# A four-layer graph network on one core: the last product of half the node blocks moved to the last layer, gathers before scatters, two bank pairs for the third layer's edges, softmax stages reordered

## Chip, cores and metric

One core of a Trainium2 chip. The time is device microseconds of one execution of the whole program. TensorE is PE, VectorE DVE, ScalarE ACT, GpSimd POOL, SyncE SP.

## What is computed

The graph has 100,000 nodes with 128 features and 25,000 edges sorted by target. Four layers follow each other, each `x = x + layer(relu(layernorm(x)))`:

```
L0: e = leaky(q[dst] . k[src]) by head; softmax over a node's edges; sum of v[src] * alpha; + h @ Wres.T
L1: out = segment_sum(xw[src] * (edge_attr @ edge_w), dst) + b
L2: h = layernorm(h) * g + b; attention by head with segment max and sum; pooled maximum; gate = sigmoid(...);
    h2 = layernorm((elu(att) * gate) @ W_hr + b_hr + h); out = elu(h2 @ W_si + b_si) + h2
L3: gcn: out = relu(segment_sum(norm * (x @ W)[row], col) + b), self loops included
```

Most nodes have no incoming edge. For such a node each layer is a chain of row operations alone. So the kernel computes all nodes as if they had none ("node blocks") and, beside them, the 25,088 (padded) edges by groups, whose last edge of each target holds that target's true row. The rows of targets are scattered over the output at the end.

## The kernel before, in words

98 node blocks of 1024 nodes (128 partitions x 8 rows) and 49 edge groups of 512 edges (128 x 4). The stages run one after the other, with a barrier between them, each a software pipeline over 49 groups and mostly 49 node blocks:

- setup: weights, masks, index tables (0 to 47 us)
- first layer's edges, with the first layer's work on node blocks 0 to 48 (`NodeNorms`, to 654)
- softmax weights "s0" (`softmax_weights`, L1301; to 731)
- the first layer's second pass, which aggregates, with node blocks 49 to 97 (`NodeNorms`; to 1310)
- second layer's edges, with all that is left of node blocks 0 to 48 (`NodeOuts`, L891; to 2214)
- third layer's edges (L1817), with all that is left of node blocks 49 to 97 (`NodeOuts` "l2n"; to 3077)
- softmax weights "s2" (to 3134)
- the third layer's second pass (to 3507)
- the last layer's edges (L2229; to the end)

Each engine runs its own list. `pipeline` (L90) makes one from a dictionary of steps: `AT` gives each step a begin in units of a group; its whole part is the delay in groups, its fraction the place in the engine's order within one turn. Engines meet through semaphores alone. Four lanes (`U`) give four buffers for most tiles.

In `NodeOuts` a block takes these steps: load n2 (`O_LOADN`, L955) and x (`O_LOADX`), multiply by the gain (L1039), add rows (L1107), layer norm (statistics L537, ACT's rough root L665, DVE's refinement L674, rows L987), transpose, scale, product with `wsi` (L1056), elu, transpose back (L1076), add x (L1122, L1128), the next layer norm (`O_NORM3`, stored to `t_n3` by `O_ST3`), and then the last layer for these nodes: transpose (`turn_3`), relu (`relu_3`, L1007), product with `w3` (L1056), output sum (`form_out`, L1136), store to `out` (`O_STO`, L971). The product takes two bias matmuls (L1054) and 8 fp32 products, shown as 16 matmuls.

The third layer's edge group: DVE copies two columns of indices (L1977, L607), POOL gathers 8 x 128 rows (`gather`, L614), PE transposes them (`TURN`, L1947) into banks 6 and 7, ACT scales (`GAIN`, L1910), PE multiplies (`FEAT`), ACT copies ft (`FS`, L1918; stored by `STF`), DVE forms the head products (`PROD`, L1984), PE multiplies for the pool and e (`EP`), ACT copies e (L1925) and the pool, DVE scans the pooled maximum (`PM`, L1994), PE forms the gate's logits (`GATE`), ACT copies them (`LOGIT`, L1932). All products of a group use banks 6 and 7, and the next group's transposes wait for the logits' copy:

```
                    wait(pe, ep_copied, at - 1)
                    wait(pe, logit_ready, at - 1)
```

Banks 0 to 5 belong to the node blocks (two each for h, y and the last product).

The last layer's group: load own rows, x3 rows and the mask (SP), gather 4 x 128 rows (POOL), 8 transposes (L2316, L2317), relu (L2302), segmented sum (L2341), total (L2345), product with `w3` (L2323), scale and bias (L2353), relu and sum (L2360), scatter 4 x 128 rows to `out` (L620). POOL's list has a group's gathers and, some groups behind, another group's scatters in each turn.

`softmax_weights` runs over 128 partitions x 1568 edges (8 heads x 16 slices): DVE scans the maximum twice and the sum twice, takes `reciprocal` (L1465) and multiplies; ACT takes the two exponentials; in "s0" the logits are first scaled by the product of two roots, which go through DRAM (`roots_lin`) to come back spread by head (16 loads at L1366).

The trace cuts the tiles' names: `l_xin` is the xin of any layer, `s_e` the e of either softmax stage, `t_n` is `t_n2` or `t_n3`.

## Time and profile before

| | us |
|---|---|
| median of three runs | 4075.9 |
| lowest, highest | 4067.3, 4080.4 |
| the profiled execution, its own time | 4057.0 |
| its span, first to last instruction | 4055.3 |

| engine | busy us | share of the span |
|---|---|---|
| PE | 2925.0 | 72% |
| DVE | 3159.2 | 78% |
| ACT | 2684.5 | 66% |
| POOL | 2442.0 | 60% |

The shares are means over stages with different bounds, so they say little by themselves. A busy time counts instructions, not the issue of a DMA or a wait. The granted TensorE clock is a fraction of 2.4 GHz: 0.50 is 1.2 GHz, and a mean between 0.50 and 1.00 mixes stretches at either. The DMA share is the mean busy share of 16 DMA engines.

### The profile page before, as it was taken

What the parts mean: (1) busy time and instruction counts of PE and PEld (TensorE: products, weight loads), DVE (VectorE), ACT (ScalarE), POOL (GpSimd) and SP (SyncE); (2) the same over time, 40 slices, a digit from 0 to 9 for tenths busy, and PEclk for the clock granted to TensorE, in tenths of its full rate; (3) what the DMA queues carried; (4) which work ended last, traced back from release to release, by engine and by line L of the source; (5) the groups of instructions that cost most, each with busy time, mean ns of one, the idle gap of its engine ahead of it and who ended that gap; (6) DMA issues with size and microseconds to landing.
All of it is one profiled execution on the core that took longest, in us unless ns stands there. A gap on an engine that the chain in (4) does not pass through costs nothing. (4 is left out here: it accounts for less than half of the span.)

```text
span 4055.3 us, 61747 instructions
## 1 busy us (share of the span) xinstructions
PE 2925.0 (72%) x15479; PEld 1966.6 (48%) x15479; DVE 3159.2 (78%) x7435; ACT 2684.5 (66%) x6291; POOL 2442.0 (60%) x2371
## 2 busy tenths in 40 slices
PE   3777773588786788888886888888882999633333
PEld 2444441456564555655654555555551677423232
DVE  5999996799997899999996677777775899533333
ACT  3888983588886787878785788888882687400000
POOL 4777771677776666666663544454440444577777
PEclk9999996788877899999998999999996899755555
DMA  4777774799886456656654566666663777533332
GB/s 125 244 251 241 250 241 132 213 279 282 289 284 214 153 195 199 193 187 197 204 187 146 172 203 204 204 204 204 204 202 118 237 270 266 177 116 121 116 114 81
DMA packets 375619, 803.03 MB, mean 198 GB/s; under 512 B 94711, under 2 KB 99432, under 8 KB 375472
## 3 DMA queue, kind: packets, MB, share of 16 engines
q1 hardware_dynamic: 315288, 712.03, 51.5%
q0 software_dynamic: 56448, 88.63, 8.8%
q10 hardware_dynamic: 3768, 1.08, 0.1%
q8 instruction: 44, 0.72, 0.1%
q14 instruction: 71, 0.58, 0.0%
HBM read 448.43 MB, written 356.25 MB: 198 GB/s over the span
## 5 line engine op out<-in xcount | busy, mean ns | idle before, releaser
L614 POOL DMA_INDIRECT l_xin<-t_n,l_index x588 | 622.5, 1059 | 493.7 <-DVE l_index L607 261.3
L614 POOL DMA_INDIRECT l_xin<-in_x_dram,l_index x392 | 450.9, 1150 | 168.8 <-issue 109.6
L2302 ACT ACTIVATE l_hT<-ps 128x1024 f32<-128x1024 f32 x49 | 50.2, 1024 | 484.3 <-PE ps L2317 484.3
L614 POOL DMA_INDIRECT l_xin<-t_x,l_index x196 | 213.0, 1087 | 205.7 <-DVE l_index L607 159.3
L1534 POOL DMA_INDIRECT row_map<-edge_row,scat_i x196 | 210.5, 1074 | 173.7 <-POOLq L81 106.3
L565 POOL TENSOR_TENSOR l2b_small<-l2b_small,half 128x4 f32<-128x4 f32 x98 | 98.6, 1006 | 299.0 <-DVE l2b_small L553 299.0
L1539 POOL DMA_INDIRECT smap_i<-row_map,src_i x196 | 219.0, 1118 | 71.6 <-issue 65.7
L620 POOL DMA_INDIRECT out_dram<-l_res,l_index x196 | 205.7, 1050 | 64.2 <-issue 56.4
L2316 PE MATMUL ps<-ident,l_xin 128*128 128x128 f32 x196 | 84.6, 431 | 186.3 <-DMA l_xin<-t_n,l_index 186.3
L2323 PE MATMUL ps<-w,l_total 128*128 128x128 f32 x392 | 100.8, 438 | 162.5 <-DVE l_total L2345 162.5
L2341 DVE TENSOR_TENSOR_SCAN l_agg<-l_same,l_agg,l_hT 128x512 f32<-128x512 f32 x48 | 61.6, 1284 | 196.2 <-ACT l_hT L2302 196.2
L565 POOL TENSOR_TENSOR l1n_small<-l1n_small,half 128x8 f32<-128x8 f32 x98 | 169.0, 1724 | 29.2 <-DVE l1n_small L553 27.7
L779 ACT ACTIVATE l0n_n<-l0n_u,l0n_small 128x128 f32<-128x128 f32 x392 | 156.0, 480 | 35.3 <-DVE l0n_small L683 35.2
L987 ACT ACTIVATE l2n_nh<-l2n_u,l2n_small 128x128 f32<-128x128 f32 x392 | 155.9, 481 | 32.9 <-DVE l2n_small L683 32.9
L2323 PEld LDWEIGHTS ps<-w,l_total 128*128 128x128 f32 x392 | 86.4, 325 | 182.1 <-DVE l_total L2345 182.1
L779 ACT ACTIVATE l0m_n<-l0m_x,l0m_small 128x128 f32<-128x128 f32 x392 | 156.0, 480 | 27.6 <-DVE l0m_small L683 27.6
L779 ACT ACTIVATE l0n_n<-l0n_x,l0n_small 128x128 f32<-128x128 f32 x392 | 155.5, 481 | 4.3 <-DVE l0n_small L683 4.3
L987 ACT ACTIVATE l2n_n<-l2n_x,l2n_small 128x128 f32<-128x128 f32 x392 | 155.5, 478 | 3.9 <-DVE l2n_small L683 3.9
L779 ACT ACTIVATE l0m_n<-l0m_u,l0m_small 128x128 f32<-128x128 f32 x392 | 155.4, 481 | 0.0
L537 DVE BATCH_NORM_STATS2 l0m_st<-l0m_x 128x6 f32<-128x256 f32 x392 | 139.4, 418 | 16.3 <-DMA l0m_x<-in_x_dram 14.8
L987 ACT ACTIVATE l1n_nh<-l1n_u,l1n_small 128x128 f32<-128x128 f32 x343 | 137.0, 480 | 15.7 <-POOL l1n_small L571 15.7
L1039 POOL TENSOR_TENSOR l1n_u<-l1n_n,g1rows 128x1024 f32<-128x1024 f32 x49 | 115.4, 2354 | 52.4 <-DMA l1n_n<-t_n 52.2
(389 smaller groups left out, 10005.0 us busy)
## 6 DMA issues: line engine op xcount, KB each, us to landing
l0n_x<-in_x_dram SPq DMA_DIRECT2D x49, 512.0 KB, 5.4
hd_e<-l_hT SPq DMA_DIRECT2D x98, 256.0 KB, 2.0
t_x<-l0n_x SPq DMA_DIRECT2D x49, 512.0 KB
t_n<-l0n_n SPq DMA_DIRECT2D x49, 512.0 KB
l0m_x<-in_x_dram SPq DMA_DIRECT2D x49, 512.0 KB, 7.4
t_x<-l0m_x SPq DMA_DIRECT2D x49, 512.0 KB
t_n<-l0m_n SPq DMA_DIRECT2D x49, 512.0 KB
l1n_n<-t_n SPq DMA_DIRECT2D x49, 512.0 KB
```

The source lines that it names most:

```text
L537: ins = v.bn_stats(st[:, k, :], src[:, 2 * k:2 * k + 2, :].rearrange("p t c -> p c t"))
L565: g.tensor_tensor(sm[:, RSTD, t], sm[:, VAR, t], half[:, t], ALU.pow).then_inc(link, 1)
L614: g.indirect_dma_start(out=dst[:, w, :], out_offset=None, in_=table, in_offset=bass.IndirectOffsetOnAxis(ap=index[:, w:w + 1], axis=0), bo ...
L620: g.indirect_dma_start(out=table, out_offset=bass.IndirectOffsetOnAxis(ap=index[:, w:w + 1], axis=0), in_=src[:, w, :], in_offset=None, bo ...
L779: ins = act.activation(dst[h % 2][:, t, :], src[h][:, t, :], ACT.Identity, scale=sm[:, RSTD, t:t + 1], bias=sm[:, NB, t:t + 1])
L987: ins = act.activation(dst[h % 2][:, t, :], src[h][:, t, :], ACT.Identity, scale=sm[:, RSTD, t:t + 1], bias=sm[:, NB, t:t + 1])
L1039: eng.tensor_tensor(self.u[h][:, :, :], self.n2[h % self.n2_depth][:, :, :], wide(g1rows), ALU.mult).then_inc(self.gain_ready, 1)
L1534: g.indirect_dma_start(out=row_map, out_offset=bass.IndirectOffsetOnAxis(ap=scat_i[:, t:t + 1], axis=0), in_=edge_row[:, t:t + 1], in_offs ...
L1539: g.indirect_dma_start(out=smap_i[:, t:t + 1], out_offset=None, in_=row_map, in_offset=bass.IndirectOffsetOnAxis(ap=src_i[:, t:t + 1], axi ...
L2316: pe.transpose(etile(h, 0, w), xin[h][:, w, :], ident[:, :])
L2323: ins = pe.matmul(etile(h, 0, w), total[h][:, w * C:(w + 1) * C], w3[:, :], start=True, stop=True)
L2341: v.tensor_tensor_scan(agg[h][:, :], same[h][:, :], hT[h][:, 0, :], last_of(agg, h, g), ALU.mult, ALU.add).then_inc(agg_done, 1)
```

## The change

1. The last product of node blocks 49 to 97 (transposes, relu, product, output sum) leaves the third layer (`NodeOuts(..., product=False)`). There x3 is stored to a new scratch tensor `t_x3`; n3 was stored already.
2. The last layer has these 49 blocks as a second stream on banks 4 to 7: load n3 and x3, transpose, relu, product, sum, store. Its edges use banks 0 to 3 in two pairs. The indices are read from the tables themselves, without copies. All 49 groups' results stay in SBUF (`res`). POOL issues all gathers, waits for the node blocks' stores, then issues all scatters. A new helper writes the lists out in full, without a loop.
3. The third layer's edges use two bank pairs, 4 and 5, 6 and 7, in turns (its y stays in 2 and 3). e and the gate's logits come from one accumulated product of 16 rows (`heads16`, `wg16`), leave in one copy and are stored together. n2 has four buffers, not two. `AT` is new for this stage and the last.
4. The softmax stages: the first scaling waits for its own 8 loads; half of the mask loads and of the first scale loads are issued by ACT; the minimum of the mask comes before that wait; the exponential of new runs before keep is done; `reciprocal` becomes exp(-ln z) on ACT with a Newton step on DVE.
5. Two index copies of the first and the third layer become one. Setup makes the 16-row tables.

```diff
+def unrolled(eng, lanes, begins, total, work):
+    order = sorted(work, key=lambda step: begins[step] % 1)
+    for i in range(-(-total // lanes) + 2):
+        for h in range(lanes):
+            for step in order:
+                k = h - int(begins[step])
+                at, lane = i + k // lanes, k % lanes
+                if 0 <= at and at * lanes + lane < total:
+                    work[step](at, lane)
...
# NodeOuts, with product=False
+                def store_x3(i, h):
+                    sp.wait_ge(self.x3_ready, i * U + h + 1)
...
+                    sp.dma_start(self.rows(t_x3, i, h), flat(self.x3[h])).then_inc(self.out_stored[h], 16)
...
# first and third layer, DVE
-                    v.tensor_copy(index[h][:, 0, :], src_i[:, bass.ds((at - 1) * EW, EW)])
-                    stage(v, dst_i, index[h][:, 1, :], at, staged)
+                    stage_pair(v, ends_i, index[h][:, :, :], at, staged)
...
# softmax_weights
+                def load_scale(eng, j, part):
+                    for k in part:
+                        eng.dma_start(scale2[DH * k:DH * (k + 1), j, :],
+                                      roots_lin[j].rearrange("(p l) -> p l", p=DH)).then_inc(respread[j], 16)
...
-                        for j in range(2):
-                            for k in range(8):
-                                sp.dma_start(scale2[DH * k:DH * (k + 1), j, :],
-                                             roots_lin[j].rearrange("(p l) -> p l", p=DH)).then_inc(respread, 16)
+                        load_scale(sp, 0, range(4))
+                        load_scale(sp, 1, range(8))
...
+                    load_neg(act, range(4, 8))
+                    if roots:
+                        act.wait_ge(spread, 64)
+                        load_scale(act, 0, range(4, 8))
...
-                    act.wait_ge(ab_ready, 1)
-                    act.activation(new[:, :], new[:, :], ACT.Exp)
-                    act.activation(keep[:, :], keep[:, :], ACT.Exp).then_inc(exp_ready, 1)
+                    act.wait_ge(new_formed, 1)
+                    act.activation(new[:, :], new[:, :], ACT.Exp).then_inc(exp_ready, 1)
...
+                    act.wait_ge(ab_ready, 1)
+                    act.activation(keep[:, :], keep[:, :], ACT.Exp).then_inc(exp_ready, 1)
+                    act.wait_ge(log_ready, 1)
+                    act.activation(inv[:, :], z[:, 1:SL + 1], ACT.Ln).then_inc(log_link, 1)
+                    act.wait_ge(log_link, 1)
+                    act.activation(inv[:, :], inv[:, :], ACT.Exp, scale=-1.0).then_inc(inv_ready, 1)
...
-                    ch.link(v.reciprocal(inv[:, :], z[:, 1:SL + 1]))
...
+                    v.wait_ge(inv_ready, 1)
+                    ch.link(v.tensor_tensor(rest[:, :], z[:, 1:SL + 1], inv[:, :], ALU.mult))
+                    ch.link(v.scalar_tensor_tensor(out=rest[:, :], in0=rest[:, :], scalar=2.0, in1=inv[:, :],
+                                                   op0=ALU.subtract, op1=ALU.mult))
...
# third layer
-            outs = NodeOuts("l2n", phase, ctx, groups, nodes - groups, (0, 2, 4), False, 2, True, True)
+            outs = NodeOuts("l2n", phase, ctx, groups, nodes - groups, (0, 2, 0), False, 4, True, True, False)
...
+            AT = dict(INDEX=0.000, GATHER=1.395, GATHER2=1.946, LOAD=0.597, TURN=1.677, GAIN=1.368, STH=4.263, FEAT=2.166,
+                      FS=1.588, STF=2.023, PROD=2.146, PSUM=2.274, POOL=1.915, PM=2.013, EGSUM=3.142, EG=2.715,
+                      STEG=4.138, O_LOADN=0.178, O_LOADX=0.000, O_GAIN=0.587, O_H2=0.666, O_STATSH=0.970, O_NORMH=1.458,
+                      O_TURNH=2.272, O_YT=1.905, O_Z=2.436, O_Y=3.000, O_EXPZ=2.032, O_ELU=2.420, O_X3=2.847,
+                      O_STATS3=3.251, O_NORM3=4.920, O_ST3=5.351, O_STO=5.275, O_GUESSH=0.979, O_REFINEH=1.312,
+                      O_GUESS3=3.538, O_REFINE3=4.287)
...
-                    wait(pe, ep_copied, at - 1)
-                    wait(pe, logit_ready, at - 1)
+                    wait(pe, pool_ready, at - 2)
+                    wait(pe, eg_ready, at - 2)
...
+                    pe.matmul(second_bank(h)[0:16, :], heads16[:, :], prod[h][:, :], start=True, stop=False)
+                    pe.matmul(second_bank(h)[0:16, :], wg16[:, 0, :], hT[h][:, 1, :], start=False, stop=False)
+                    pe.wait_ge(pm_done, at)
+                    pe.matmul(second_bank(h)[0:16, :], wg16[:, 1, :], pm[h][:, :], start=False, stop=True
+                              ).then_inc(eg_sum, 1)
...
# last layer
+            res = sb("l3_res", [P, groups, EG], F32, ctx)
...
+            AT = dict(LOAD=2.035, TURN=1.716, RELU=3.320, AGG=1.058, MM=2.900, OUT=1.933, N_LOADN=1.077, N_LOADX=2.084,
+                      N_TURN=0.444, N_RELU=2.273, N_SUM=1.408, N_OUT=0.778, N_ST=4.317)
...
+                def load_n(i, h):
+                    wait(sp, nt_ready, i * U + h - 1)
+                    sp.dma_start(flat(n3[h % 2]), node_rows(t_n3, i, h)).then_inc(n_loaded[h], 16)
...
+                def load_x(i, h):
+                    wait(sp, out_stored[h], 16 * i)
+                    sp.dma_start(flat(x3[h]), node_rows(t_x3, i, h)).then_inc(x_loaded[h], 16)
...
+                for k in range(groups):
+                    wait(g, t_ready, k + 1 - U)
+                    for w in range(EW):
...
+                for h in range(U):
+                    g.wait_ge(out_stored[h], 16 * turns(h))
+                for k in range(groups):
+                    g.wait_ge(res_ready, k + 1)
+                    for w in range(EW):
...
+                def turn_n(i, h):
+                    pe.wait_ge(n_loaded[h], 16 * (i + 1))
+                    wait(pe, out_ready, i * U + h - 1)
...
+                def sum_n(i, h):
+                    pe.wait_ge(nT_ready, i * U + h + 1)
...
+                def form_n(i, h):
...
+                    v.scalar_tensor_tensor(out=flat(x3[h]), in0=node_banks(h), scalar=0.0, in1=flat(x3[h]), op0=ALU.max,
+                                           op1=ALU.add).then_inc(out_ready, 1)
```

## Rows read from the trace of the kernel before

**Rows 1.** Windows, one a stage; the first line names the columns.

```profile
core 0: us, PE busy (x) PEld busy (x) DVE busy (x) ACT busy (x) POOL busy (x), PEclk, DMA share, GB/s
...
2213.98:3076.79 862.81, 733.45 (x3920) 441.52 (x3920) 640.64 (x1274) 676.38 (x1472) 410.11 (x392) 0.95 0.58 196
...
3506.60:4055.30 548.70, 196.39 (x784) 163.35 (x784) 207.00 (x490) 50.20 (x49) 418.18 (x392) 0.50 0.37 114
```

**Rows 2.** Chain that ended last, its summary by line.

```profile
by line: POOL l_xin L614 4.3%; issue 3.6%; POOL out_dram L620 3.4%; DMA l_xin<-t_n,l_index 0.5%; PE ps L2323 0.4%; DVE l_agg L2341 0.2%; PE ps L2316 0.2%; ACT l_hT L2302 0.2%; DVE l_scaled L2353 0.2%; PE ps L2317 0.1%; DVE l_total L2345 0.1
```

**Rows 3.** Timeline of POOL in the last layer, and its last scatter.

```profile
3701.57 1.00 POOL L614 DMA_INDIRECT l_xin<-t_n,l_index  x1 [0.31 <-issue]
...
3705.79 0.98 POOL L620 DMA_INDIRECT out_dram<-l_res,l_index  x1 [0.31 <-issue]
...
4048.88 0.98 POOL L620 DMA_INDIRECT out_dram<-l_res,l_index  x1 [0.30 <-issue]
```

**Rows 4.** One line (L1039) of the third layer, 49 instructions.

```profile
L1039 DVE TENSOR_TENSOR l2n_u<-l2n_n,g1rows x49: 1199/1225/1227, 2217.7 to 3019.4; 128x1024 f32<-128x1024 f32 x49
```

**Rows 5.** Windows in the steady part of five stages.

```profile
150.00:600.00 450.00, 346.06 (x1595) 195.69 (x1596) 424.87 (x1214) 401.10 (x1025) 351.47 (x304) 0.93 0.73 244
850.00:1250.00 400.00, 328.21 (x1694) 239.59 (x1693) 377.53 (x1074) 334.46 (x859) 298.47 (x269) 0.85 0.86 284
1400.00:2100.00 700.00, 590.19 (x3464) 416.54 (x3463) 667.21 (x1459) 559.07 (x1346) 461.95 (x436) 0.94 0.61 195
2300.00:3000.00 700.00, 615.70 (x3313) 370.50 (x3312) 542.47 (x1082) 570.99 (x1244) 349.73 (x334) 0.97 0.61 205
3180.00:3450.00 270.00, 270.00 (x1651) 195.12 (x1651) 248.78 (x549) 215.41 (x471) 125.32 (x197) 1.00 0.78 266
```

**Rows 6.** Waits of ACT, PE and DVE, 2300 to 3000 us.

```profile
ACT l_hT L1910 <- PE ps L1947: 31.5, 41, 2.0
...
PE ps L1048 <- DVE l2n_x L1136: 52.8, 32, 2.6
...
DVE l2n_u L1039 <- DMA l2n_n<-t_n: 56.8, 35, 3.3
```

**Rows 7.** Groups by line and shape, 2300 to 3000 us (third layer).

```profile
L1136 DVE SCALAR_TENSOR_TENSOR l2n_x<-ps,l2n_x 128x1024 f32<-128x1024 f32 x42 | 51.2, 1219 | 1.1 <-PE ps L1056 0.6
...
L1007 ACT ACTIVATE l2n_hT<-ps 128x1024 f32<-128x1024 f32 x42 | 43.1, 1027 | 41.2 <-PE ps L1048 41.2
...
L1925 ACT ACTIVATE l_e<-ps 8x512 f32<-8x512 f32 x42 | 24.7, 587 | 5.0 <-PE ps L1959 4.8
...
L1977 DVE COPY l_index<-smap_i 128x4 int32 x35 | 5.7, 162 | 0.0
```

**Rows 8.** Timeline of PE, third layer, at full clock, then at half.

```profile
2701.43 1.06 PE L1947 MATMUL ps<-ident,l_xin 128*128 128x128 f32 x8 [0.54 <-ACT l_g L1932]
...
2702.96 2.05 PE L1056 MATMUL ps<-w,l2n_hT 128*128 128x128 f32 x16
...
2231.98 1.97 PE L1947 MATMUL ps<-ident,l_xin 128*128 128x128 f32 x8 [23.78 <-DMA l_xin<-t_n,l_index]
...
3064.89 1.03 PE L1054 MATMUL ps<-bias,ones 3*128 3x512 bf16 x2 [1.12 <-ACT l2n_hT L1007]
...
3065.85 3.78 PE L1056 MATMUL ps<-w,l2n_hT 128*128 128x128 f32 x16
```

**Rows 9.** Windows of 20 us in the first layer's second pass.

```profile
810.00:830.00 20.00, 18.12 (x94) 13.12 (x92) 19.20 (x55) 18.11 (x47) 15.42 (x16) 0.83 0.93 297
```

**Rows 10.** Timeline of the first softmax, all engines.

```profile
664.53 7.24 SPq L1366 DMA_DIRECT2D s_scale<-roots_lin  x16
677.04 1.79 DVE L1434 TENSOR_TENSOR s_e<-s_e,s_scale 128x1568 f32<-128x1568 f32 x1 [16.85 <-DMA s_scale<-roots_lin]
...
698.52 1.49 ACT L1389 ACTIVATE s_keep<-s_keep 128x1568 f32<-128x1568 f32 x1
...
710.97 9.94 DVE L1465 RECIPROCAL s_inv<-s_z 128x1568 f32<-128x1568 f32 x1
```

More of the change, by code:

```diff
@@ L2231, in sem, with bufs @@
                 return phase.semaphore("l3_" + name)
-            def bufs(name, shape, dt=F32):
-                return [sb(f"l3_{name}{h}", shape, dt, ctx) for h in range(U)]
+            def bufs(name, shape, dt=F32, depth=U):
+                return [sb(f"l3_{name}{h}", shape, dt, ctx) for h in range(depth)]
             def sems(name):
                 return [sem(f"{name}{h}") for h in range(U)]
+            blocks = nodes - groups
+            res = sb("l3_res", [P, groups, EG], F32, ctx)
@@ new lines, in edge_tile, with node_banks, last, node_rows @@
+            def edge_tile(h, k, w):
+                return btile(2 * (h % 2) + k, w)
+            def node_banks(h):
+                return bk(4 + 2 * (h % 2), 2)
+            def last(i, h):
+                return isinstance(i, int) and i * U + h == blocks - 1
+            def node_rows(table, i, h):
+                start = N - GN if last(i, h) else (i * U + h + groups) * GN
+                return table.rearrange("n c -> (n c)")[bass.ds(start * C, GN * C)].rearrange("(p w) -> p w", p=P)
+            assert blocks == groups
@@ L2272, in _ @@
+                unrolled(sp, U, AT, groups, {"LOAD": load, "N_LOADN": load_n, "N_LOADX": load_x, "N_ST": store})
             @block.gpsimd
             def _(g):
+                table_limit = g.to_reg(N + EP - 1)
                 limit = g.to_reg(N - 1)
-                table_limit = g.to_reg(N + EP - 1)
-                def fetch(i, h):
-                    at = i * U + h + 1
-                    wait(g, t_ready, at - U)
-                    g.wait_ge(staged, at)
-                    g.sem_inc(passed, 1)
-                    gather(g, xin[h], t_n3, index[h][:, 0, :], gathered[h], table_limit)
@@ L2296, in _ @@
+                g.wait_ge(scattered, 16 * EW * groups)
             @block.scalar
@@ L2322, in product @@
                     for w in range(EW):
-                        ins = pe.matmul(etile(h, 0, w), total[h][:, w * C:(w + 1) * C], w3[:, :], start=True,
+                        ins = pe.matmul(edge_tile(h, 0, w), total[h % 2][:, w * C:(w + 1) * C], w3[:, :], start=True,
                                         stop=True)
                     ins.then_inc(mm_ready, 1)
-                pipeline(pe, U, AT, groups, {"TURN": turn_rows, "MM": product})
+                def turn_n(i, h):
+                    pe.wait_ge(n_loaded[h], 16 * (i + 1))
+                    wait(pe, out_ready, i * U + h - 1)
+                    for t in range(W):
+                        ins = pe.transpose(btile(4 + 2 * (h % 2) + t // 4, t % 4), n3[h % 2][:, t, :], ident[:, :])
+                    ins.then_inc(nt_ready, 1)
+                def sum_n(i, h):
+                    pe.wait_ge(nT_ready, i * U + h + 1)
+                    bank = 4 + 2 * (h % 2)
+                    for b in range(2):
+                        pe.matmul(bk(bank + b), ones3[:, :], bias3[:, :], start=True, stop=False)
+                    for t in range(W):
+                        ins = pe.matmul(btile(bank + t // 4, t % 4), nT[0][:, t, :], w3[:, :], start=False,
+                                        stop=t % 4 == 3)
+                    ins.then_inc(sum_ready, 1)
+                pipeline(pe, U, AT, groups, {"TURN": turn_rows, "MM": product, "N_TURN": turn_n, "N_SUM": sum_n})
             @block.vector
             def _(v):
-                def indices(i, h):
-                    wait(v, gathered[h], 16 * EW * i)
-                    stage(v, smap_i, index[h][:, 0, :], i * U + h + 1, staged)
                 def aggregate(i, h):
@@ L2356, in form_out @@
                     ins.then_inc(scaled_ready, 1)
                     v.wait_ge(scaled_ready, at)
-                    wait(v, scattered[h], 16 * EW * i)
-                    stage(v, scat_i, index[h][:, 1, :], at, scat_staged)
-                    v.scalar_tensor_tensor(out=flat(res[h]), in0=flat(scaled[h]), scalar=0.0, in1=flat(xe[h]),
-                                           op0=ALU.max, op1=ALU.add).then_inc(out_ready, 1)
-                pipeline(v, U, AT, groups, {"INDEX": indices, "AGG": aggregate, "OUT": form_out})
+                    v.wait_ge(loaded[h], 48 * (i + 1))
```

329 lines of the change are left out of this document (184 added, 145 removed).

## The prediction, made before the changed kernel ran

> **What bounds the kernel now.** I read the page, then windows cut at the first instruction of each stage, then steady windows, waits and groups inside the stages that the change rewrites. Two stages matter. The third layer lasts 862.8 us and the last layer 548.7 us [rows 1]. The chain that ended last lies wholly in the last layer, and over half of it is POOL [rows 2]. The reader is to see there that each indirect DMA occupies POOL for about 1.0 us with 0.3 us of issue behind it, gathers and scatters alike [rows 3]: 8 of them make 10.4 us of the 11 us step. The last scatter is followed by 6.4 us to the end of the span (4048.9 to 4055.3) [rows 1, 3]. PE there runs at clock 0.50, that is 1.2 GHz, and is busy for a third of the stage.
>
> In the third layer the first and the last of 49 gain multiplications start 801.7 us apart, so a step is 801.7 / 48 = 16.70 us [rows 4]. Its busiest engine, PE, is busy 88% of the steady part. In four other stages the busiest engine reaches 94% (DVE, twice), 95% (DVE) and 100% (PE) [rows 5], so this stage is bound by waits between engines: ACT waits for edge transposes, PE for the output sum on DVE, DVE for the n2 load [rows 6]. One pair of banks for the edges, and one chain through the last product, tie the engines together.
>
> **The third layer after the change.** Per step it loses 8 transposes, a product of 16 matmuls with its bias, ACT's relu of 1024 columns, ACT's copy of e (e and the gate logits now leave in one copy) and DVE's output sum. From the steady row and the groups [rows 5, 7, 8], per step:
> - ACT 570.99 / 700 x 16.70 = 13.6, less 1.03 and 0.59: 12.0 us.
> - DVE 542.47 / 700 x 16.70 = 12.9, less 1.22 and at most 0.16 for an index copy: 11.6 us.
> - PE 615.70 / 700 x 16.70 = 14.7, less 1.06 and 2.05: 11.5 us, a little less without the bias.
> - POOL 8 x 1.3 = 10.4 us.
>
> ACT becomes the largest. At the 95% of the other stages a step takes 12.6 us. I take 13.0, because DVE and PE lie within 0.5 us of ACT and the n2 load is queued on SP behind a store that waits for ACT. Storing x3 in a scratch tensor costs what storing the output did. That is 48 x (16.70 - 13.0) = 178 us less. The tail loses, in series and at half clock, 1.97 + 1.02 + 3.78 + 1.22 = 8 us [rows 7, 8]. Together **-186 us**. Bounds: 12.0 us (ACT without a gap, -234) and 16.7 us (nothing but the tail, -8). The wider edge banks add no instruction. Their cover is the ring of two pairs; without it a step is what it is now.
>
> **The last layer after the change.** It now does, beside the edges, 49 node blocks: load n3 and x3, 8 transposes, relu, product, sum, store. All gathers come first, then all scatters, after the last node store. Its time is a head, 48 steps, a drain and 196 scatters.
>
> Work of one step. POOL 4 x 1.3 = 5.2. DVE 207.0 / 49 + 1.22 = 5.4 [rows 1, 7]. ACT two relus, 2.1. PE at full clock 1.06 + 1.06 + 2.05, half of 2.05 for the edge product, and 0.5 for the bias (half of 1.03): 5.7. At half clock 1.97 + 1.97 + 3.78 + 1.9 + 1.03 = 10.7 [rows 8]. The transfers: own rows, mask, x3 rows and gathered rows of 256 KB, two node loads and a store of 512 KB, 2.62 MB in all. The first layer's second pass moved 284 GB/s in its steady part, at a DMA share of 0.86 [rows 5], and 297 GB/s at a share of 0.93 in its best full stretch with indirect DMAs beside it [rows 9]. So the step is 2.62 MB / 297 = 8.8 us, or 9.2 at 284. I take **9.0 us**: transfers, not POOL, bound this phase. The low bound is 2.62 MB / (284 / 0.86) = 7.9 us; the high one is PE's 10.7 at half clock. I assume a mostly full clock, since the second pass has 0.85 with PE busy 82% [rows 5], while 5.7 / 9.0 is 63% and slower phases raise that.
>
> The Trainium skill, "DMA: Bandwidth & Descriptors", section Specifications, puts HBM's limit for a core at some 358 GB/s. By that figure 2.62 MB are an estimated 7.3 us and the forecast would be about 82 us lower; no stretch read here moved that much, so the sum goes by the rows.
>
> Head: the first n2 load of the third layer takes 3.7 us from the stage's start to its use [rows 1, 4], then transposes, relu, bias and product at half clock, 1.97 + 1.02 + 1.03 + 3.78: 11.5. Steps: 48 x 9.0 = 432. Drain: the last sum 1.2 and two stores one behind the other, not shown in the trace; at 3.7 us each, like the load, 7.4. They could hide behind each other (3.7) or cost 11. Scatters: 195 x 1.29 + 6.4 = 258 [rows 3]. The scatters now stand alone, with nothing but themselves to hide. Sum 710 us against 548.7: **+161 us**.
>
> **Softmax stages.** Passes over 1568 columns take 1.79 us on DVE and 1.49 on ACT [rows 10]. First stage: DVE now waits for 8 of the scale loads, issued 4 each by SP and ACT, and not 16. Sixteen issues take 7.24 us, four 1.8: -5.4. The reduction goes into that wait (-1.8), the exponential of new runs beside DVE's work on keep (-1.5). The reciprocal of 9.94 us goes; two more DVE passes come and ACT's Ln and Exp hide behind two passes: 4 x 1.79 + 9.94 = 17.1 becomes 6 x 1.79 = 10.7, -6.4. Together -15.1. Second stage: -1.5, and 3 x 1.79 + 9.94 = 15.3 becomes 3.3 (two ACT passes with their signals, now exposed) + 4 x 1.79 = 10.5, -4.8; the mask loads, issued by two engines, give 0 to 1.8, I take 1.0. Together -7.3. Sum **-22 us**; between -12 and -28.
>
> **Small edits.** The first layer (DVE busy 94% [rows 5]) loses one index copy of 0.16 us a step [rows 7], mostly overlapped by its neighbour: -4 us, between 0 and -8. The setup's extra memsets and the second head table are five instructions on DVE, covered by loads and transposes that it waits for; uncovered no more than 1 us. 0.
>
> **Sum.** -186 + 161 - 22 - 4 = -51 us. The profiled execution took 4057.0 us (span 4055.3); it lies 19 us below the median of the three runs, 4075.9. So 4006 on its scale and **4025 us** as a median. The forecast's own range, with 12.6 to 13.8 and 8.6 to 9.4 us for the two steps, is 3987 to 4083.
>
> **Rivals.**
> - **Slower: PE stays at 1.2 GHz in the last layer.** Every step begins with loads, and PE idles until they land. For it: that stage is at clock 0.50 now. Against: the second pass, with as many loads, holds 0.85, and at half clock PE would be busy all the time, and the stage where it is (the last of the steady rows) shows 1.00 [rows 5]. It decides once the granted clock falls below 5.7 / 9.0 = 0.63. The step is then 10.7, +82 us: 4107. Behind it stands the Trainium skill, "TensorE: Matmul & The Clock Gate", section "HAM oscillation — how this bites in real kernels", by which matmul bursts parted by DMA waits fall back to the throttled rate each time; the last layer's 0.50 agrees with that rule, the second pass's 0.85 does not. Chance 0.17.
> - **Slower: the third layer keeps waiting.** In SP's order the n2 load stands behind the store of ft, which waits for ACT's copy, so the load reaches DVE late, 1.6 us a step as in the row of DVE's wait [rows 6] (56.8 / 35). With DVE at 11.6 of 13.0 nothing absorbs it: 14.6 us, +77: 4102. It decides when the load takes over some 7 us. Chance 0.13.
> - **Much faster: transfers reach full share.** A last-layer step of 7.9 us, -53: 3972. For it: a share of 0.86 was no limit in the second pass, DVE was. Chance 0.13.
> - **The two bank pairs do nothing**, since each engine's order is fixed and TURN still waits its turn. The third layer then only loses the removed work on its largest engine, PE, 3.1 us a step, giving 13.6 and 4054. That lies inside the range. Chance 0.05.
>
> **Numbers.** The forecast has 0.52. Less than 0.3% (12 us) can't be told from no change in a measurement of this kernel. Faster: 0.47 of the forecast, 0.13 of the third rival, 0.05 of the last, 0.02 of the slower two: 0.67. Slower: 0.02 of the forecast and 0.22 of the first two rivals: 0.24. Same: 0.09. The range runs from a little below the third rival to just above the first: 3958 to 4112.
>
> **What would show it.** Third-layer gains 12.6 to 13.8 us apart and ACT busy over 88%; edges' transposes no longer waited for by ACT. In the last layer a gather phase of some 450 us at 280 GB/s or more, clock above 0.63, then a phase of some 258 us in which only POOL works. Softmax stages 15 and 7 us shorter, with no reciprocal. Wrong would be: a gather phase near 530 us at clock 0.5 with PE busy throughout (first rival), a DVE waiting for n2 in most steps of the third layer (second), or scatters slower than 1.3 us each, which no term allows for.

## The result, and the profile after

| | before | after |
|---|---|---|
| median, us (four runs each) | 4075.1 | 3926.0 |
| lowest to highest | 4067.3 to 4080.4 | 3919.6 to 3932.5 |
| profiled execution, its span | 4057.0, 4055.3 | 3932.5, 3930.8 |

The ratio of the medians is 0.966, with an interval of 0.963 to 0.9685: 149 us or 3.4% faster. The forecast was 4025 us with a range down to 3958, so the kernel is faster by more than the range allowed. The two profiled spans differ by 124.5 us only: the profiled execution of before lies 18 us below the median of its runs, that of after 6.5 above. The stages are compared by these two executions.

Windows of the changed kernel, each cut at the first instruction of a stage: second pass of the first layer, third layer, second softmax, last layer. They stand against the rows of before in [rows 1]:

```profile
core 0: us, PE busy (x) PEld busy (x) DVE busy (x) ACT busy (x) POOL busy (x), PEclk, DMA share, GB/s
...
712.53:1295.81 583.28, 453.18 (x2303) 332.52 (x2303) 516.58 (x1470) 458.68 (x1178) 426.65 (x392) 0.82 0.83 265
...
2202.19:2899.80 697.61, 564.91 (x2646) 311.69 (x2646) 576.53 (x1176) 590.36 (x1373) 451.23 (x392) 0.94 0.74 242
2899.80:2951.30 51.50, 1.69 (x6) 0.52 (x6) 32.93 (x27) 11.83 (x9) 0.00 (x0) 0.50 0.30 94
...
3330.52:3930.80 600.28, 268.95 (x2058) 231.97 (x2058) 240.84 (x392) 95.82 (x98) 422.90 (x392) 0.77 0.63 233
```

Stage by stage, the change of length in us, forecast against measured:

| stage | forecast | measured |
|---|---|---|
| third layer | -186 | 697.6 - 862.8 = -165.2 |
| last layer | +161 | 600.3 - 548.7 = +51.6 |
| softmax stages | -15.1, -7.3 | -13.9, -5.8 |
| setup and first layer | -4 | -4.3 |
| the three stages not rewritten | 0 | +3.8, +2.6, +6.7 |
| sum | -51 | -124.5 |

One term carries the error: the last layer costs 109 us less than forecast. Its steady part, then its scatters, beside the steady part of the third layer (the first line):

```profile
2300.00:2800.00 500.00, 423.30 (x1988) 231.94 (x1986) 430.58 (x878) 443.07 (x1036) 339.32 (x293) 0.96 0.77 252
3360.00:3640.00 280.00, 224.72 (x1747) 194.03 (x1746) 203.61 (x333) 82.15 (x84) 203.77 (x174) 0.99 1.04 394
3680.00:3920.00 240.00, 0.00 (x0) 0.00 (x0) 0.00 (x0) 0.00 (x0) 181.16 (x185) 0.50 0.14 45
```

The first and last of 49 gains (third layer), output sums (last layer) and the 196 scatters, from the views by tile:

```profile
L1083 DVE TENSOR_TENSOR l2n_u<-l2n_n,g1rows x49: 1212/1218/1224, 2208.1 to 2860.4; 128x1024 f32<-128x1024 f32 x49
...
L2486 DVE SCALAR_TENSOR_TENSOR l_x<-ps,l_x x49: 1218/1225/1226, 3341.9 to 3662.1; 128x1024 f32<-128x1024 f32 x49
...
L2392 POOL DMA_INDIRECT out_dram<-l_res,scat_i x196: 977/982/1257, 3666.8 to 3920.9; - x196
```

The reader is to see three things. First, the last layer's step is (3662.1 - 3341.9) / 48 = 6.67 us, not 9.0: the core moves 394 GB/s at a flat share of 1.04, and the busiest engine, PE, is busy 80%. PE's clock is 0.99, so its work fits. Second, only POOL works after that, 254.1 us for 195 scatters and 9.9 us after the last begins. Third, the third layer's step is (2860.4 - 2208.1) / 48 = 13.59 us, and ACT, the busiest, is busy 89%.

Waits in 3360 to 3640 us, by engine and then those of SP's queue, say what ends last in the last layer: loads and stores.

```profile
DVE l_x L2486 <- DMA l_x<-t_x: 67.8, 41, 2.5
PE ps L2437 <- DMA l_n<-t_n: 55.3, 40, 2.5
```

```profile
SPq L2365 <- DMA out_dram<-l_x: 63.7, 42, 2.2
SPq L2361 <- PE ps L2437: 61.0, 42, 2.5
```

DVE waits for x3 in 41 of 42 steps, PE for n3 in 40, and SP can't refill an x3 buffer before its store has landed, which takes 13.1 us (median). So a chain of transfers, each about two steps long (a load of x3 takes 11.9 us to land), sets the pace; the summary of the chain that ended last has "DMA out_dram<-l_x 7.6%; POOL out_dram L2392 4.9%" where POOL's gathers stood before [rows 2].

### The profile page after: what moved, and what is told of

It is laid out like the page before. It is cut to its first block and busy times, and to the rows that moved or that the text cites. A ratio compares the mean times of both kernels' runs of the same rounds, so it can differ in the third digit from the quotient of the medians.

```text
span 3930.8 us, 60955 instructions
## 1 busy us (share of the span) xinstructions
PE 2835.4 (72%) x15479; PEld 1909.1 (49%) x15479; DVE 3107.7 (79%) x7196; ACT 2649.5 (67%) x6247; POOL 2490.2 (63%) x2371
## 5 line engine op out<-in xcount | busy, mean ns | idle before, releaser
L647 POOL DMA_INDIRECT l_xin<-t_n,l_index x392 | 451.2, 1151 | 230.7 <-issue 133.9
L2383 POOL DMA_INDIRECT l_xin<-t_n,maps_i x196 | 230.0, 1173 | 88.7 <-issue 48.9
L1616 POOL DMA_INDIRECT maps_i<-row_map,ends_i x196 | 218.2, 1113 | 70.8 <-issue 65.2
L2392 POOL DMA_INDIRECT out_dram<-l_res,scat_i x196 | 192.9, 984 | 84.7 <-issue 62.1
L2410 ACT ACTIVATE l_nT<-ps 128x1024 f32<-128x1024 f32 x49 | 50.2, 1024 | 235.9 <-PE ps L2437 235.9
L566 DVE BATCH_NORM_STATS2 l0n_st<-l0n_x 128x6 f32<-128x256 f32 x392 | 139.3, 418 | 3.6 <-DMA l0n_x<-in_x_dram 3.4
L870 PEld LDWEIGHTS ps<-wres,l0m_hT 128*128 128x128 f32 x784 | 126.6, 253 | 29.0 <-issue 29.0
L870 PE MATMUL ps<-wres,l0m_hT 128*128 128x128 f32 x784 | 137.7, 347 | 0.0
```

The costliest lines, as they stand in the source:

```text
L566: ins = v.bn_stats(st[:, k, :], src[:, 2 * k:2 * k + 2, :].rearrange("p t c -> p c t"))
L647: g.indirect_dma_start(out=dst[:, w, :], out_offset=None, in_=table, in_offset=bass.IndirectOffsetOnAxis(ap=index[:, w:w + 1], axis=0), bo ...
L870: ins = pe.matmul(btile(t // 4, t % 4), self.hT0[0][:, t, :], wres0[:, :], start=False, stop=t % 4 == 3 and not self.sum_on_pe)
L1616: g.indirect_dma_start(out=smap_i[:, t:t + 1], out_offset=None, in_=row_map, in_offset=bass.IndirectOffsetOnAxis(ap=src_i[:, t:t + 1], axi ...
L2383: g.indirect_dma_start(out=xin[k % U][:, w, :], out_offset=None, in_=t_n3, in_offset=bass.IndirectOffsetOnAxis(ap=smap_i[:, t:t + 1], axis=0),
L2392: g.indirect_dma_start(out=out, out_offset=bass.IndirectOffsetOnAxis(ap=scat_i[:, t:t + 1], axis=0), in_=res[:, k, w * C:(w + 1) * C], in_ ...
```

## The experiments

They stand in the order of the questions. Where one number is given without an interval, it is of a single execution, and the comparison goes by the stages of its trace, not by the whole time.

### What limits the last layer, and why was the step forecast too long?

**A slower DVE in the last layer.** The transfers stay, seven passes of 512 columns a step are added:

```diff
+                    for n in range(7):
+                        v.wait_ge(filled_in, 7 * (at - 1) + n + 1)
+                        v.tensor_tensor(filler[0][:, :], filler[1][:, :], filler[1][:, :], ALU.add).then_inc(filled_in, 1)
```

> Seven more DVE passes of 512 columns a step in the last layer, on a tile of their own (some 0.69 us each, 4.8 us in all), nothing else. DVE is busy 4.9 us of the 6.67 us step now, so the step becomes DVE's, some 9.7 to 10 us, and the same 2.62 MB a step move at some 265 to 270 GB/s. Theory A (the DMA share is not proportional to the bytes: an engine counts as busy while it waits for others, so the 0.86 at 284 GB/s in the first layer's second pass was no sign of a full 330 GB/s): the share here falls less than the rate, to 0.8 or more. Rival B (the share is proportional to the bytes, and the second pass's traffic costs more a byte): the share falls with the rate, to 0.68 to 0.70. Whole kernel: 48 x 3.2 = 150 us slower than the changed kernel.

Measured: 4063.0 us. Window of its steady part, then the output sums:

```profile
3350.00:3750.00 400.00, 303.56 (x1714) 254.22 (x1715) 388.83 (x613) 81.73 (x81) 188.38 (x167) 0.77 0.83 271
```

```profile
L2489 DVE SCALAR_TENSOR_TENSOR l_x<-ps,l_x x49: 1209/1215/1224, 3324.9 to 3792.4; 128x1024 f32<-128x1024 f32 x49
```

The step is 467.5 / 48 = 9.74 us. DVE is busy 97%, PE waits for nothing that a transfer ends, and yet the DMA share is 0.83. At 271 / 394 of the rate, a share in proportion would be 0.72. That is theory A: the same transfers at the pace of another engine show nearly the share of the second pass (0.86 at 284 GB/s [rows 5]). Divided as in the forecast, 271 / 0.83 gives a "full share" of 327 GB/s for transfers that reach 394. That is the method of the forecast's low bound (284 / 0.86 = 330), tried where the answer is known, and it falls short by 17%.

**Fewer bytes in the last layer.** The masks of 45 of the 49 groups are not loaded:

```diff
+                    if g < U:
                         sp.dma_start(same[h][:, :], mask_row(0, g)).then_inc(loaded[h], 16)
...
```

> The last layer loads the mask for its first four groups alone (it leaves out the masks of the other 45 groups, so the sums over edges there are not the right ones): 2.36 MB a step in place of 2.62. Theory (the gather phase is bound by the bytes that the DMA engines move): the step falls from 6.67 us in proportion, to 6.0, the rate stays at 390 to 395 GB/s, 32 us less for the kernel. Rival 1 (it is bound by the round trip of a load behind the store of the block four back, or by PE): the step stays at 6.6 to 6.7 and the rate falls to 355. Rival 2 (a broadcast row is dearer a byte than the rest): the step falls by more than 0.7 us.

Measured: 3879.4 us. The window and the sums:

```profile
3350.00:3590.00 240.00, 213.87 (x1674) 184.72 (x1673) 193.56 (x319) 78.20 (x80) 190.01 (x165) 1.00 1.03 395
```

```profile
L2487 DVE SCALAR_TENSOR_TENSOR l_x<-ps,l_x x49: 1215/1225/1226, 3320.5 to 3609.6; 128x1024 f32<-128x1024 f32 x49
```

A step of 289.1 / 48 = 6.02 us, at 395 GB/s: the bytes fell by a tenth (2.62 to 2.36 MB) and so did the step. As the theory said, bytes bind the gather phase, and a load that is spread over partitions costs no more than its bytes.

**Stores or loads.** On top of that, 512 KB more a step, once as a second store and once as a load:

```diff
# more stores
+                    if not last(i, h):
+                        sp.dma_start(node_rows(t_n2, i, h), flat(x3[h])).then_inc(out_stored[h], 16)
...
# more loads
+                    wait(sp, again_loaded[h], 16 * i)
+                    sp.dma_start(flat(again[h]), node_rows(t_n2, i, h)).then_inc(again_loaded[h], 16)
```

> As e2_light_last (the masks of 45 of 49 groups are left out: 2.36 MB a step, 6.00 us, 395 GB/s), with a second store of the same 512 KB a step in the last layer, into a table that nothing reads there: 2.88 MB a step, of which 36% are stores, the share that they have in e7_extra_short. Theory A (stores are what makes the first layer's second pass slower per byte than the last layer): the rate falls to 315 to 345 GB/s, a step to 8.4 to 9.2 us. Theory B (the rate doesn't depend on the share of stores): 390 to 396 GB/s, 7.3 to 7.4 us.

> The counterpart of e9_more_stores: the same bytes, but the extra 512 KB a step are a load from a table into a buffer that nothing reads (masks of 45 groups left out as there). Both theories expect 390 to 396 GB/s and steps of 7.3 to 7.4 us; a lower rate would say that the number or the queueing of transfers on SP matters, and not their direction.

Measured: 3944.1 and 3948.2 us. Steady window with more stores, then with more loads:

```profile
3380.00:3640.00 260.00, 205.04 (x1502) 178.00 (x1503) 174.28 (x286) 71.29 (x72) 166.19 (x143) 0.95 1.03 401
```

```profile
3380.00:3640.00 260.00, 203.54 (x1480) 177.13 (x1478) 173.74 (x283) 69.35 (x70) 163.87 (x142) 0.94 1.03 397
```

Sums lie 346.9 / 48 = 7.23 and 349.0 / 48 = 7.27 us apart. The direction makes no difference here; the theory that stores are dear is out for the last layer.

### What limits the pass from which the forecast took its rate?

**Short statistics.** In the first layer's second pass the statistics read 32 columns (16 of each of two rows), not 256, and no transfer changes:

```diff
-                ins = v.bn_stats(st[:, k, :], src[:, 2 * k:2 * k + 2, :].rearrange("p t c -> p c t"))
+                ins = v.bn_stats(st[:, k, :], src[:, 2 * k:2 * k + 2, 0:cols].rearrange("p t c -> p c t"))
...
+                cols = 16 if self.sum_on_pe else C
```

> The changed kernel, but in the first layer's second pass the twelve statistics instructions a step (four of them groups of 256 columns for each of three tensors, two at a time) read 32 columns instead of 256. It leaves out most of the statistics' input, so its values differ; no transfer changes. DVE, busy 93% of that pass in the changed kernel (372.64 of 400 us, 11.3 us a step at 279 GB/s and a DMA share of 0.85), loses an estimated 12 x 0.3 = 3.6 us if all twelve shrink, 1.8 if half do; ACT needs 328.58 / 400 x 11.3 = 9.3 us. Theory A (the 284 to 297 GB/s on which the forecast's 9.0 us step rests was DVE's demand and no limit of the transfers): the step falls to 9.4 to 10.2 us, the pass moves 310 to 335 GB/s, and the stage is 50 to 85 us shorter. Theory B (these transfers, smaller and partly broadcast, are near their own limit there at a share of 0.85): the step stays above 10.8 us and the rate below 297 GB/s.

Measured: the first and the last of DVE's 49 maxima in the changed kernel's pass, then in this one's:

```profile
L907 DVE TENSOR_TENSOR l0m_u<-l0m_x,l0m_st x49: 1210/1239/1279, 745.2 to 1281.9; 128x1024 f32<-128x1024 f32 x49
```

```profile
L909 DVE TENSOR_TENSOR l0m_u<-l0m_x,l0m_st x49: 1212/1219/1221, 742.9 to 1251.7; 128x1024 f32<-128x1024 f32 x49
```

The step falls from 11.18 to 10.60 us, between the two theories. DVE falls to 74% busy and now waits for loads (44.9 us of 400 for x). The mean hides two halves. POOL scatters words into the row map up to some 990 us and gathers them from there on; windows in each half, first of the changed kernel, then with short statistics:

```profile
800.00:960.00 160.00, 117.61 (x640) 86.33 (x639) 143.14 (x407) 125.93 (x325) 117.71 (x113) 0.90 0.92 267
1060.00:1220.00 160.00, 137.81 (x682) 101.61 (x681) 151.92 (x434) 134.69 (x345) 121.46 (x108) 0.81 0.81 283
```

```profile
800.00:960.00 160.00, 130.43 (x642) 95.02 (x641) 107.20 (x412) 126.93 (x328) 118.85 (x114) 0.82 0.89 269
1060.00:1220.00 160.00, 141.85 (x743) 105.34 (x741) 123.38 (x471) 144.48 (x378) 121.27 (x108) 0.85 0.88 310
```

So DVE was the limit in the second half alone, 283 to 310 GB/s, where theory A is right. In the first half a lighter DVE changes nothing, 267 and 269 GB/s, and loads of x land there after 13.7 us against 5.9 in the second half: transfers were the limit, as theory B said.

**A second load of 512 KB a step in that pass**, with the full and with the short statistics:

```diff
+                    if self.sum_on_pe:
+                        wait(sp, self.again_loaded[h], 16 * i)
+                        sp.dma_start(flat(self.again[h]), self.rows(a["x"], i, h)).then_inc(self.again_loaded[h], 16)
```

> The changed kernel, with a second load of the same 512 KB of node rows in every step of the first layer's second pass, into a buffer that nothing reads. Without it a step takes 11.18 us and moves 3.12 MB at 279 GB/s. Theory A (the transfers had room there, DVE was the limit): the step stays at 11.2 to 11.6 us and the rate rises to 315 to 326 GB/s. Theory B (the rate near 297 GB/s was the transfers' own limit in that pass): 3.64 MB at 297 GB/s make 12.3 us, 53 us more for the stage.

> The extra load together with the short statistics of e5_short_stats (most of the statistics' input is left out). With the short statistics alone the step was 508.8 / 48 = 10.60 us (first to last line L909), with DVE busy 74% and SP waiting 154.8 us of 400 for ACT's rows before it issues a store. Theory A (what then binds is the order of ACT, SP's queue and the time a load takes, not bytes): the step stays at 10.6 to 11.1 us and the rate reaches 328 to 343 GB/s, above anything that the first layer showed. Theory B (bytes bind at about 300 GB/s once DVE is light): 3.64 MB at 300 make 12.1 us.

Measured: the steps are 570.5 / 48 = 11.89 and 573.0 / 48 = 11.94 us, so with this load DVE no longer matters. Both lie between the numbers of the two theories, the second nearer to theory B. The windows of the run with short statistics, again with scatters and then with gathers of words:

```profile
800.00:960.00 160.00, 114.98 (x555) 84.17 (x554) 91.72 (x353) 106.59 (x277) 117.65 (x113) 0.83 0.95 275
1060.00:1220.00 160.00, 135.26 (x669) 98.62 (x668) 109.40 (x421) 132.58 (x343) 119.92 (x111) 0.81 0.90 324
```

**The same without the scatters into the row map** (the gathers move to the pass's start):

```diff
-                for t in range(T):
-                    g.indirect_dma_start(out=row_map, out_offset=bass.IndirectOffsetOnAxis(ap=scat_i[:, t:t + 1], axis=0),
...
...
-                g.wait_ge(map_put, 16 * T)
```

> As e7_extra_short (short statistics and a second 512 KB load a step in the first layer's second pass), and POOL's 196 scatters into the row map are left out as well, so the map has the wrong rows; its 196 gathers start at once and end near 990 us, and after that POOL issues nothing in the pass. In e7_extra_short the rate was 275 GB/s at a share of 0.95 while POOL scattered (800 to 960 us) and 324 at 0.90 while it gathered (1060 to 1220 us); the last layer moved 394. Theory A (scatters of 128 words of 4 bytes each hold the other transfers up): 800 to 960 us now moves 315 to 335 GB/s, and 1060 to 1220 us more still, 350 to 394. Theory B (what caps the pass is its own mix of transfers, more stores and more short rows than the last layer's): 800 to 960 us stays at 265 to 285, or both windows come to the same 320 to 330.

```profile
800.00:960.00 160.00, 127.15 (x638) 93.75 (x637) 104.45 (x402) 125.25 (x327) 119.34 (x112) 0.81 0.91 315
...
1060.00:1220.00 160.00, 134.77 (x661) 99.32 (x659) 109.39 (x422) 129.89 (x337) 0.00 (x0) 0.80 0.91 323
```

Each theory has a half of it. Without scatters the first window moves 315 and not 275 GB/s, as theory A said. But the second stays at 323 with POOL silent, as theory B said. So the scatters of 4-byte words cost the other transfers about an eighth of their rate, though they are some 60 KB in 160 us; word gathers cost nothing that shows. What holds the rest at 323 is not shown. The last layer's runs speak against the direction of the transfers. SP waits for ACT's rows there for 40.9 us of 160, in front of a store, so its queue is not always filled. Whether that is all, or the form of the pass's transfers takes part, stays open.

### The third layer

**Back to one pair of banks, with before's order:**

```diff
-                return bk(4 + 2 * (h % 2), n)
+                return bk(4, n)
...
-                    wait(pe, pool_ready, at - 2)
-                    wait(pe, eg_ready, at - 2)
+                    wait(pe, pool_ready, at - 1)
+                    wait(pe, eg_ready, at - 1)
...
```

(and the begins of before in `AT`.)

> The third layer without the last product, but with its edges on one pair of banks (4 and 5) and the step order of before. Theory (the two pairs are what frees the step from the chain of one group, and the removed product alone takes off what it weighed on PE): a step of 14.5 to 15.5 us in place of 13.6, the stage 45 to 90 us longer than in the changed kernel, ACT waiting for PE's transposes in most steps. Rival (the removed work is all, the pairs do nothing): 13.6 us and the stage within 10 us of 698.

Measured: 4054.4 us; the gains:

```profile
L1083 DVE TENSOR_TENSOR l2n_u<-l2n_n,g1rows x49: 1198/1225/1227, 2196.3 to 2980.1; 128x1024 f32<-128x1024 f32 x49
```

The step is 783.8 / 48 = 16.33 us, 2.74 us over the changed kernel's, far more than any theory gave. With one pair and the old order, a third of a microsecond (16.70 to 16.33) is all that removing the last product gives, though it took 3.1 us of PE's work away. DVE waits for the n2 load again (51.5 us of 450), although n2 keeps its four buffers. The run changed the banks and the order together, so it doesn't part them, and its waits don't either: PE's transposes wait for the previous group's copy, the wait that one pair brings, in 9 steps for 7.2 us of 450 in all. Which of the two carries the gain stays open.

**Gathers from the tables themselves.** POOL's list is written out and reads `maps_i`; DVE makes no copy of indices:

```diff
-                    g.wait_ge(staged, at)
-                    g.sem_inc(passed, 1)
-                    gather(g, xin[h][:, 0:EW, :], t_n2, index[h][:, 0, :], gathered[h], limit)
+                for k in range(groups):
+                    wait(g, t_ready, k + 1 - U)
+                    for side in range(2):
+                        for w in range(EW):
+                            t = k * EW + w
+                            g.indirect_dma_start(
+                                out=xin[k % U][:, side * EW + w, :], out_offset=None, in_=t_n2,
+                                in_offset=bass.IndirectOffsetOnAxis(ap=maps_i[:, side, t:t + 1], axis=0),
...
```

> The third layer's gathers read the index tables themselves: POOL's list is written out, DVE's index copy goes. In the changed kernel two or three steps of 12.0 us (ACT without a gap) are followed by one of some 16.5 us, in which PE waits for the gathers and POOL had waited 2 to 5 us for DVE's index copy. Theory (the copy, late in DVE's order, is what holds the gathers back): all steps 12.0 to 12.4 us, the stage 58 to 75 us shorter, the kernel 1.5 to 1.9% faster than the changed one. Rival (POOL is at its own limit there, with gathers that take up to 2 us beside DVE's work): steps stay above 13.2 us and the stage loses under 20 us.

Why this was tried: in the changed kernel ACT's copies of ft come 12.4 and 12.0 us apart, then 16.6, and POOL's gathers wait for the copy of indices, which stands in DVE's list (59.7 us of 450). Timelines of ACT and of POOL:

```profile
2519.53 0.60 ACT L1995 ACTIVATE l_fs<-ps 128x512 f32<-128x512 f32 x1 [2.24 <-PE ps L2027]
...
2531.88 0.58 ACT L1995 ACTIVATE l_fs<-ps 128x512 f32<-128x512 f32 x1
...
2543.90 0.58 ACT L1995 ACTIVATE l_fs<-ps 128x512 f32<-128x512 f32 x1
...
2560.49 0.60 ACT L1995 ACTIVATE l_fs<-ps 128x512 f32<-128x512 f32 x1 [2.11 <-PE ps L2027]
```

```profile
2535.74 1.42 POOL L647 DMA_INDIRECT l_xin<-t_n,l_index  x1 [5.26 <-DVE l_index L640]
```

Measured: median 3849.2 us, ratio to before 0.949 (0.946 to 0.951). The gains and the steady window:

```profile
L1083 DVE TENSOR_TENSOR l2n_u<-l2n_n,g1rows x49: 1211/1218/1225, 2202.3 to 2784.0; 128x1024 f32<-128x1024 f32 x49
```

```profile
2300.00:2750.00 450.00, 410.27 (x2005) 222.70 (x2003) 433.33 (x854) 443.64 (x1043) 354.59 (x314) 1.00 0.87 287
```

The step is 581.7 / 48 = 12.12 us and ACT is busy 98.6%: the long third step is gone, and what is left is ACT's own work, 12.0 us, the forecast's lower bound. In the changed kernel PE waited 39.6 us of 450 for gathers and ACT 28.2 us for PE's transposes of them; neither wait is left. POOL's loop went together with the copy, so the run doesn't part the two; the 59.7 us of waiting for the copy point to the copy.

### The softmax stages

**The reciprocal put back** in place of ACT's Ln and Exp and DVE's Newton step:

```diff
-                    v.wait_ge(inv_ready, 1)
...
+                    ch.link(v.reciprocal(inv[:, :], z[:, 1:SL + 1]))
```

> Both softmax stages take the reciprocal on DVE again; all else is the changed kernel. By the prediction's terms the first stage gets 6.4 us longer (62.4 to 68.8) and the second 4.8 (51.5 to 56.3), the kernel 11 us. A rival in which the order of the exponentials and loads gave the whole gain would leave both within 1 us.

Measured: 3925.8 us, which doesn't tell it from the changed kernel, whose four runs lie 13 us apart. The trace does. From the second sum scan to the end of the last pass the changed kernel takes 693.83 to 708.01 us = 14.2, with the reciprocal 691.97 to 712.37 = 20.4: 6.2 us more (in the second stage 13.8 and 18.7: 4.9). The forecast's terms were 6.4 and 4.8. Timeline of this kernel:

```profile
691.97 3.48 DVE L1531 TENSOR_TENSOR_SCAN s_z<-s_keep,s_z,s_new 128x1568 f32<-128x1568 f32 x1
...
698.90 9.94 DVE L1536 RECIPROCAL s_inv<-s_z 128x1568 f32<-128x1568 f32 x1
```

### A better order for the scatters

The scatters stand alone for 264 us, while POOL is busy 73% of the gather phase. Groups 0 to 22 target rows below 50,176, which no node block of the last layer writes. So these may be scattered between the gathers (`put` issues one group's four scatters):

```diff
...
+                    if k >= 6 and k % 2 == 0 and done < spread_over:
+                        put(done, out[0:groups * GN, :], early_limit)
+                        done += 1
+                while done < early:
...
-                for k in range(groups):
+                for k in range(early, groups):
```

> The last layer's scatters of the first 23 edge groups are issued between the gathers, one group's every other turn, 4 of them behind the last gathers; they go to rows below 50,176 alone, which are final before this layer (so for these edges: the first 23 groups' targets all lie there). Theory (now that transfers bound the node blocks at 6.67 us and POOL works 5.2 us of it, the layer as a whole is bound by POOL's 392 indirect DMAs of 1.3 us): the layer takes 392 x 1.31 + some 20 = 530 to 545 us in place of 600, and the 22.6 us wait for the last node stores is gone; the kernel 55 to 70 us faster. Rival (the scatters slow the node blocks or each other in the full DMA engines): over 570 us.

Measured: median 3842.1 us, ratio to before 0.9475 (0.945 to 0.950). The output sums and the steady window:

```profile
L2499 DVE SCALAR_TENSOR_TENSOR l_x<-ps,l_x x49: 1210/1218/1225, 3317.2 to 3687.3; 128x1024 f32<-128x1024 f32 x49
```

```profile
3360.00:3640.00 280.00, 208.06 (x1441) 180.98 (x1440) 168.58 (x275) 69.29 (x69) 217.82 (x205) 0.89 0.95 346
```

The last layer lasts 3305 to 3839.6, some 534 us. A step is 7.71 us instead of 6.67, since POOL now bounds it (6 indirect DMAs of 1.3 us in a mean step), and 104 scatters are left. The chain that ended last is POOL's again. This order holds for this graph alone, whose targets are sorted.

**Both together:**

> The direct gathers of the third layer and the early scatters of the last together. The two stages do not meet, so the gains should add: 115 to 145 us below the changed kernel's 3926, near 3795. If a gain is shared or given back in the stage between them, less than 100.

Measured: median 3781.6 us (3774.3 to 3790.3), ratio to before 0.933 (0.930 to 0.936). From the changed kernel's 0.966 the direct gathers take 0.017 and the early scatters 0.018, together 0.035; 0.033 was measured, so the two gains nearly add up. It beats both kernels.

## Why the prediction was wrong, step by step

**The failed step: "So the step is 2.62 MB / 297 = 8.8 us, or 9.2 at 284."** The mechanism was right (transfers, not POOL, bound the gather phase), its size was not. The measured step is 6.67 us; 48 x 2.33 = 112 us, all of the stage's miss of 109 (head, drain and scatters give 2 us back). The rate was taken from a pass in which DVE was busy 94% to 96%, and the forecast named that itself, under the third rival. The runs part the error. The 284 covers both halves of the pass, and in the second half DVE set the pace (283 GB/s, with short statistics 310). The 297 is a window of 20 us in the first half [rows 9], where transfers did set the pace, but beside scatters into the row map that the last layer's gather phase doesn't have: 275 with them, 315 without. (It wasn't the best stretch of the kernel before either: 1150 to 1170 us moved 304 at a share of 0.87.) The rest, from 323 to the 394 of the last layer, is the largest part, and its cause stays open.

**"The low bound is 2.62 MB / (284 / 0.86) = 7.9 us"** was no bound. A share is not a part of a capacity: the last layer's transfers show 0.83 at 271 GB/s and 1.04 at 394. So the third rival, which came nearest, was too slow as well.

The forecast set aside an estimate of 7.3 us from the Trainium skill, "DMA: Bandwidth & Descriptors", section Specifications. The measured rate is 10% above the 358 GB/s stated there. The Trainium skill, "Perfetto Trace Analysis", section Roofline, says that a core that runs alone can pull more than this share, up to some 435 GB/s of its DMA engines. The trace agrees, with 394 to 401 GB/s; by 435 GB/s the step would be an estimated 6.0 us.

**First rival, the clock: false here.** It was given 0.17. PE waits for n3 in 40 of 42 steps and the granted clock stays at 0.99. The work is 224.7 / 280 x 6.67 = 5.35 us a step, 80% of it. With the step stretched to 9.74 us it was 0.77. The rule in the Trainium skill, "TensorE: Matmul & The Clock Gate", section "HAM oscillation — how this bites in real kernels", by which bursts parted by DMA waits fall back, did not come to bear: the DMA waits of its example are longer than those of the last layer, which were 1.4 us on average (55.3 / 40), 2.5 at most.

**The other terms of the last layer.** Head to the first sum 11.4 us, forecast 11.5. Drain from the last sum to the first scatter 4.7, forecast 8.6: of the two stores only the last is seen, 2.9 us from its issue at 3663.9. Scatters 264.0, forecast 258: the last one takes 9.9 us to the end, not 6.4, and a scatter with its issue takes 1.30, not 1.29. With the steps, 11.4 + 320.2 + 4.7 + 264.0 = 600.3.

**The third layer: -165.2, forecast -186.** The mechanism held, inside the forecast's 12.6 to 13.8 us a step: ACT is the largest, 12.0 us in the steps that run without a gap. The cause of what is above it was not the one named. The n2 load is not waited for (5.7 us over all 49 steps, the second rival is false); the index copy in DVE's list is what held POOL's gathers and, through PE, ACT, as far as the direct gathers show (the loop went with it). Without it the step is 12.12. The tail saved 18 us, from the last gain to the stage's end 57.4 before and 39.4 after, where 8 was forecast; a longer head takes back 2.

**"The two bank pairs do nothing"** (0.05) gave a step of 13.6 us, and 13.59 was measured, but by coincidence: it took the 3.1 us of removed work for the whole gain, and with one pair and before's order that work gives 0.37 us. Whether the pairs themselves do nothing stays open, since the order changed with them. The forecast's sums by busy time reached nearly the right size, but they don't show that the bank pairs and the order together carry 131 of the 149 us of the steps.

**Softmax and small edits** were within 3 us in sum. **The stages not rewritten** are 13 us longer in this execution than in the profiled one of before, where 0 was forecast. The code of these is the same, and that execution of before was 18 us below its median; no run was made to settle it.

## What to carry to other kernels

Take a transfer limit only from a stretch in which engines wait for transfers, loads take long to land, and no engine is near full, and see that no other kind of DMA, such as scatters of single words, runs beside it; a rate from a stretch that an engine paces is a lower bound of the capacity, and dividing it by the DMA share doesn't mend that. When work moves to a stage with another bound, price it in that stage's own resource (bytes) and try the whole span of rates that the resource could have. Look at what stands in another engine's list ahead of an indirect DMA: a 0.16 us copy of indices, with the loop of POOL's list, cost 1.5 us a step.

## What the runs showed of the hardware

- One core alone moved 394 to 401 GB/s over 240 us and more, with stores at 18% to 36% of the bytes, and loads of 512 KB then landed after 10.5 to 15.3 us (medians), where they took 3.6 to 5.9 with a slower DVE.
- The DMA share read 0.83 at 271 GB/s and 1.04 at 394 with the same transfers: it is not a capacity measure, and goes over 1.
- Scatters of 128 words of 4 bytes, one every 1.3 us, took the other transfers from 315 to 275 GB/s; gathers of such words took nothing (324 with them, 323 without). The Trainium skill, "DMA: Bandwidth & Descriptors", section Specifications, asks for at least 512 bytes a transfer, since smaller ones are read, changed and written back; the scatters fit that rule, the gathers do not show it.
